# Turning the heads and the second layer norm with transposing transfers in a fused attention and recurrent-gate kernel

## The chip, the cores and the metric

One Trainium2 chip, all 8 cores, one launch. Every core runs the same program on its own share of the queries; no core speaks to another. The metric is the device time of the slowest core in microseconds. In the texts TensorE, DVE (VectorE), ScalarE (ACT in the profile), GpSimd (POOL) and SyncE (SP) are the engines of a core.

## The reference, cut to what matters

```python
# x: (8, 1024, 512) f32; 16 heads of 32; all weights 512x512 (in_proj 1536x512)
n = layernorm(x)
q, k, v = split(n @ in_proj.T)                 # causal attention over 1024 tokens
heads = softmax(mask(q k / sqrt(32))) v        # (8, 1024, 512)
x = x + heads @ out_proj.T                     # the output projection
y = layernorm(x)                               # the second layer norm
c = in_c
for t in range(8):                             # the leading axis is the time of the recurrence
    f, i = sigmoid(y[t] @ wf.T + c @ uf.T + bf), sigmoid(y[t] @ wi.T + c @ ui.T + bi)
    g = tanh(y[t] @ wc.T + c @ uc.T + bc)
    c = f * c + i * g
x = x + tanh(y @ wo.T + c @ uo.T + bo)
```

## The kernel before

Core number `core` owns every eighth token: 128 queries (NQ) in each of 8 batches. It computes the keys and values of all 1024 tokens of a batch itself. Values of high precision travel as two f16 halves, a high and a low one ("split"), and a product is made of three passes of TensorE (`three_pass`).

The attention part is one long list of steps, `TIMELINE`, written out by hand in `timeline()`. Each engine (SyncE too) runs through the same list and takes the stages that it has a function for, so the list is the order of work on every engine's queue. The list is made of groups n (8 batches x 4 groups of 4 heads) with 8 units u each. A unit computes 128 keys' scores, exponentials and, three units later, their product with the values. Beside them stand steps for coming groups: keys of group n + 2 in units 0 to 2, values of the next batch in units 3 to 6, the row maxima of group n + 1 (`max_chunk`, the first in unit 1), the layer norm of the batch after the next, the splitting of the recurrence's weights (`piece_...`).

Transfers are issued by SyncE alone. `keys_low(n + 2, 1)` in unit 3 issues 12 transfers from kstage to ks (which stack the halves for the scores), each of 64 KB; `queries_low(b + 1)` in unit 0 of a batch's second group (g = 1) issues 12 from qstage to qs. The lines are 635 and 644. PSUM has three work banks that are used in turn (`take(use)` waits until the one that is used again has been read).

The output of attention of batch b - 1 is finished during batch b, by the table `TAIL`: stage to (g, u). heads_norm divides by the sums; heads_high and heads_low split it into `parts` (ScalarE line 1116, DVE line 1483); heads_turn makes eight transposes of 128x128 into a PSUM bank (line 799, through `turn_parts`), and ScalarE copies the bank to `turned` (line 1128); project_out multiplies by the output weights (`w_o1`, line 788); add_own adds the residual to give x1 (line 1498), which SyncE stores (line 670); then the second layer norm, its split and its turning in the same way. SyncE stores `turned` to DRAM as x2 (line 674), and the recurrence reads it back. Within a unit the steps of `TAIL` stand ahead of the values' product of that unit and behind its keys and values_in steps. For the last batch the same steps are put between the gate steps of the recurrence's first time step.

The wait of a max_chunk for the stacked keys is:

```python
                if k == 0:
                    pe.wait_ge(k_stacked, 16 * STACK_DMAS * (n + 1))
```

Of the kernel before, what the change touches and what calls it, by code (L numbers as in the profile page):

```python
# [18 lines left out]
ACT = mybir.ActivationFunctionType  # L19
AX_X = mybir.AxisListType.X  # L20
F32 = mybir.dt.float32
F16 = mybir.dt.float16
# [4 lines left out]
P = 128  # L27
# [49 lines left out]

TAIL = {"heads_norm": (0, 6), "heads_high": (0, 7), "heads_low": (1, 0), "heads_turn": (1, 1), "project_out": (1, 2),  # L80
        "add_own": (1, 6), "ln2_stats": (1, 7), "ln2_apply": (2, 0), "ln2_high": (2, 0), "ln2_low": (2, 1),
        "ln2_turn": (2, 2)}

# [50 lines left out]
def timeline():  # L134
# [3 lines left out]
    def add(*step):  # L138
        steps.append(step)
# [83 lines left out]
    for n in range(GROUPS):  # L223
        b, g = divmod(n, NG)
        for u in range(UNITS):
# [35 lines left out]
            if (g, u) == (1, 0) and b + 1 < B:  # L261
                add("queries_low", b + 1)
            for stage, at in TAIL.items():
                if b and (g, u) == at:
# [27 lines left out]

    last_tail = [(stage, B - 1) for stage in TAIL]

# [38 lines left out]
def work_uses():  # L333

    uses = {}
    for stage, *at in TIMELINE:
        if stage in ("first_turn", "queries", "max_rows", "heads_turn", "project_out", "ln2_turn", "output_x", "output_c",
                     "piece_reduce", "piece_scale") or \
                stage in ("keys", "values_in") and at[-1] == 1:
            key = (stage, *(at[:-1] if stage in ("keys", "values_in") else at))  # L340
            uses[key] = len(uses)
    return uses


USE = work_uses()
FILLED_BY = list(USE)


def build(nc, a):
    with ExitStack() as ctx:  # L350
        ctx.enter_context(nc.allow_non_contiguous_dma(reason="means and scales of 8 tokens a partition"))

        def sb(name, shape, dt):
            return ctx.enter_context(nc.sbuf_tensor(name, shape, dt))

        def sem(name):
            return ctx.enter_context(nc.semaphore(name))
# [40 lines left out]
        parts = sb("parts", [P, HL, E], F16)  # L398
        turned = sb("turned", [P, HL, EC, NQ], F16)
# [89 lines left out]
        parts_high, parts_done, turned_done = sem("parts_high"), sem("parts_done"), sem("turned_done")  # L489
        own_loaded, x1_done, x1_stored = sem("own_loaded"), sem("x1_done"), sem("x1_stored")  # L490
        var2_done, eps2_added, rstd2_done, x2_normed, x2_stored = sem("var2_done"), sem("eps2_added"), sem("rstd2_done"), sem("x2_normed"), sem("x2_stored")
# [11 lines left out]
        def bank_of(use):  # L503
            return WORK + use % WORK_BANKS

        def work(use):
            return ps[:, bank_of(use), :]
# [22 lines left out]
        def run(stages):  # L530
            for stage, *at in TIMELINE:
                if stage in stages:
                    stages[stage](*at)
# [9 lines left out]
        def _(sp):  # L543
# [21 lines left out]
            def load_piece(k):  # L565

                i = k % PIECES
                if k >= 2:
                    sp.wait_ge(piece_topped, min(k - 1, PIECES))
                if k - 2 >= PIECES:  # L570
                    sp.wait_ge(piece_done, k - 1 - PIECES)
                sp.dma_start(piece_v[:, k % 2], a["w_ff"][i // EC, i % EC]).then_inc(piece_loaded[k % 2], 16)
# [83 lines left out]
            def piece_low(i):  # L656
                sp.wait_ge(piece_done, i + 1)
                sp.dma_start(ff_dram[i // EC, :, :, i % EC, :], piece_parts[:, i % 2]).then_inc(piece_stored[i % 2], 16)  # L658
                if PIECES + i + 2 < 2 * PIECES:
                    load_piece(PIECES + i + 2)  # L660

            def heads_norm(b):

                if b:
                    sp.wait_ge(x1_done, b)
                sp.dma_start(x_own[:, :], a["x_own"][b]).then_inc(own_loaded, 16)
# [3 lines left out]
                sp.dma_start(x1_dram[b], x1[:, :]).then_inc(x1_stored, 16)  # L670

            def ln2_turn(b):
                sp.wait_ge(turned_done, 2 * b + 2)
                sp.dma_start(x2_dram[b], turned[:, :, :, :].rearrange("p l e q -> p (l e q)")).then_inc(x2_stored, 16)

            def load_ff(part):
# [39 lines left out]
            def output(b):  # L716
# [4 lines left out]
                 "second_loads": second_loads, "token_stats": token_stats, "token_moments": moments_out,  # L721
                 "moments_in": moments_in, "load_chunk": load_chunk, "keys_low": keys_low,
                 "queries_low": queries_low, "masks": masks, "piece_top": piece_top, "piece_low": piece_low,
                 "heads_norm": heads_norm, "add_own": add_own,
                 "ln2_turn": ln2_turn, "load_ff": load_ff, "load_x2": load_x2, "output": output})
            sp.wait_ge(out_stored, 16 * B)


        @block.tensor
        def _(pe):  # L730
            def take(use):

                if use < WORK_BANKS:
                    return
                stage, *at = FILLED_BY[use - WORK_BANKS]
                if stage == "first_turn":
                    pe.wait_ge(first_turned[at[0] % 2], at[0] // 2 + 1)
                if stage == "keys":
                    pe.wait_ge(k_done, 2 * at[0] + at[1] + 1)
                if stage == "queries":  # L740
                    pe.wait_ge(q_done, at[0] + 1)
                if stage == "values_in":
                    pe.wait_ge(v_done, at[0] * TT + at[1] + 1)
                if stage == "max_rows":
                    pe.wait_ge(max_in, at[0] + 1)
                if stage == "heads_turn":
                    pe.wait_ge(turned_done, 2 * at[0] + 1)
                if stage == "project_out":
                    pe.wait_ge(x1_done, at[0] + 1)
                if stage == "ln2_turn":  # L750
                    pe.wait_ge(turned_done, 2 * at[0] + 2)
                if stage == "output_x":
                    pe.wait_ge(zx_done, at[0] + 1)
                if stage == "piece_reduce":
                    pe.wait_ge(ff_rowed, 1)
                if stage == "piece_scale":
                    pe.wait_ge(ff_scaled, 1)
# [36 lines left out]
            def turn_parts(use, part):  # L794
                bank = work(use).bitcast(F16)
                for l in range(HL):
                    for e in range(EC):
                        at = (l * EC + e) * P
                        last = nc.tensor.transpose(bank[:, at:at + P], part(l, e), ident16[:, :])
                last.then_inc(work_ready, 1)  # L800
# [122 lines left out]
                                                stop=(u, h, l) == (UNITS - 1, HG - 1, HL - 1), skip_group_check=True)  # L923
                last.then_inc(values_done, 1)

            def turn(use, count):

                take(use)
                pe.wait_ge(parts_done, count)
                turn_parts(use, lambda l, e: parts[:, l, e * P:(e + 1) * P])  # L930

            def heads_turn(b):
                turn(USE["heads_turn", b], 2 * b + 1)

            def ln2_turn(b):
                turn(USE["ln2_turn", b], 2 * b + 2)

            def project_out(b):
                use = USE["project_out", b]
                take(use)  # L940
                pe.wait_ge(turned_done, 2 * b + 1)
                pe.wait_ge(w_done, 4)
                three_pass(work(use), lambda l, e: turned[:, l, e, :], lambda l, e: w_o1[:, l, e, :],
                           True, True).then_inc(work_ready, 1)
# [42 lines left out]
            def output_c():  # L987
# [3 lines left out]
                for e in range(EC):  # L991
# [4 lines left out]
                last.then_inc(work_ready, 1)  # L996

            run({"first_turn": first_turn, "queries": queries, "keys": keys, "values_in": values_in, "max_chunk": max_chunk,
                 "max_rows": max_rows, "scores": scores, "values": values, "heads_turn": heads_turn,
                 "ln2_turn": ln2_turn, "project_out": project_out, "gate_x": gate_x, "gate_c": gate_c,  # L1000
                 "output_x": output_x, "output_c": output_c, "weight_tops": weight_tops, "piece_reduce": piece_reduce,
                 "piece_scale": piece_scale})

# [2 lines left out]
        def _(act):  # L1006
            def filled(use):
                act.wait_ge(work_ready, use + 1)
# [103 lines left out]
            def split(count):  # L1112

                if count > 1:
                    act.wait_ge(turned_done, count - 1)
                nc.scalar.activation(parts[:, 0], normed[:, :], ACT.Copy).then_inc(parts_high, 1)

            def heads_high(b):
# [3 lines left out]
            def ln2_high(b):  # L1122
                act.wait_ge(x2_normed, b + 1)
                split(2 * b + 2)

            def turn(use):
                filled(use)
                nc.scalar.activation(turned[:, :, :, :].rearrange("p l e q -> p (l e q)"), work(use).bitcast(F16), ACT.Copy
                                     ).then_inc(turned_done, 1)

            def heads_turn(b):
                if b:
                    act.wait_ge(x2_stored, 16 * b)
                turn(USE["heads_turn", b])

            def ln2_turn(b):

                act.wait_ge(x1_done, b + 1)
                turn(USE["ln2_turn", b])

            def piece_high_part(i):
                k = PIECES + i
# [26 lines left out]
            def output(b):  # L1169
                act.wait_ge(pre_done, b + 1)  # L1170
                if b >= 2:
# [3 lines left out]
            run({"masks": masks, "first_high": first_high_, "first_copy": first_copy,  # L1175
                 "weight_split": weight_split, "chunk_high": chunk_high, "queries": queries, "keys": keys,
                 "values_in": values_in, "max_rows": max_rows, "scores": scores, "heads_copy": heads_copy,
                 "heads_high": heads_high, "ln2_high": ln2_high, "heads_turn": heads_turn, "ln2_turn": ln2_turn,
                 "piece_high": piece_high_part, "gate_c": gate_c, "output_x_copy": output_x_copy, "output": output})


# [477 lines left out]
```

## Time and profile before

| | us |
|---|---|
| median of 2 runs | 866.06 (865.77 to 866.36) |
| the profiled execution, its own time | 865.65 |
| its span on the slowest core (core 0) | 863.8 |
| spans of the 8 cores | 851.9 to 863.8 |
| granted clock of TensorE, mean | 0.963 to 0.971 |

The span runs from the first to the last instruction of a core. The rest of the execution's time, 1.85 us, lies around it. A batch of attention takes about 77 us; attention ends at about 710 us, and the recurrence ends the span.

### The profile page before, as it was taken

Reading aid. Unit: us, or ns where it says so; the run is one execution under the profiler, and the core shown is the slowest. Engines: PE = TensorE matmul, PEld = TensorE weight load, DVE = VectorE, ACT = ScalarE, POOL = GpSimd, SP = SyncE. Lnnn points to the kernel's source line nnn. Section 1 sums busy time; section 2 is a strip of 40 time slices with the busy share of each in tenths; the row PEclk is TensorE's granted clock in tenths of the full one; section 3 lists DMA queues with packets and bytes.
Section 4 is the critical chain, followed back from the end, with each engine's and each line's share of the span. In section 5 each row is a group of like instructions: output and inputs, shape, how many; then the busy total and the mean of one; then the engine's idle time right before and its main releaser. Section 6 shows DMA issues by size and latency. Waiting matters only on the chain.

```text
span 863.8 us, 21208 instructions; the slowest of 8 cores (851.9 to 863.8 us)
## 1 busy us (share of the span) xinstructions
PE 746.2 (86%) x8343; PEld 479.2 (55%) x8343; DVE 546.2 (63%) x1226; ACT 463.8 (54%) x940; POOL 382.1 (44%) x372
## 2 busy tenths in 40 slices
PE   0569589899899879989988988999888898999992
PEld 0344255455456445545644554555544477999991
DVE  5775866885784878488757847674535514344347
ACT  3323445655665646566757756676646553223223
POOL 6314634964764656377457636752423330000002
PEclk9979799999999999999999999999989999999997
DMA  8626166656466464656565663644835700300002
GB/s 257 206 50 196 27 176 176 186 148 178 137 219 185 114 184 136 188 153 198 165 188 156 190 186 104 175 114 117 296 76 175 228 15 14 124 2 2 2 3 98
DMA packets 74658, 119.71 MB, mean 139 GB/s; under 512 B 26176, under 2 KB 37440, under 8 KB 72512
## 3 DMA queue, kind: packets, MB, share of 16 engines
q1 hardware_dynamic: 74560, 118.37, 46.6%
q8 instruction: 66, 1.08, 0.5%
q14 instruction: 32, 0.26, 0.1%
HBM read 75.28 MB, written 14.74 MB: 104 GB/s over the span
## 4 chain that ended last, share of the span: by engine, by line
PE 41%; SPq 18%; DVE 13%; DMA 10%; POOL 8%; issue 6%; ACT 3%; DVEq 0%; ACTq 0%; POOLq 0%
PE ps L788 32%; SPq L635 12%; POOL xn L1273 3%; SPq L644 3%; POOL pt L1280 3%; DMA piece<-in_w_ff 3%; PE ps L921 3%; DMA ks<-kstage 2%; PE ps L903 2%; PE ps L866 2%; DMA moments<-moments_dram 1%; DVE xt L1416 1%; DMA xt<-in_x_t 1%; SPq L658 1%; POOL token_moments L1253 1%
## 5 line engine op out<-in xcount | busy, mean ns | idle before, releaser
L1280 POOL TENSOR_TENSOR pt<-p,pt 128x512 f16<-128x512 f32 (+7 forms) x256 | 204.4, 806 | 263.7 <-ACT p L1100 263.1
L788 PE MATMUL ps<-xn,w_in 128*128 128x512 f16 (+1 forms) x1152 | 222.5, 341 | 2.0 <-DVE xn L1360 1.8
L1454 DVE CUSTOM_DVE_ANT_0 unmaxed<-ps,mask_q 128x512 bf16<-128x512 f32 x192 | 130.6, 687 | 135.5 <-PE ps L866 92.9
L788 PE MATMUL ps<-w_in,xn 128*128 128x512 f16 x768 | 187.3, 383 | 1.6 <-DVE xn L1425 1.6
L1097 ACT ACTIVATE pt<-ps,exp_scale 128x512 f16<-128x512 f32 (+7 forms) x256 | 128.0, 500 | 101.2 <-PE ps L905 101.1
L788 PEld LDWEIGHTS ps<-xn,w_in 128*128 128x128 f16 x1152 | 96.6, 102 | 81.5 <-issue 13.1
L1100 ACT ACTIVATE p<-ps,exp_scale 128x512 f32<-128x512 f32 (+7 forms) x256 | 128.2, 501 | 10.6 <-POOL pt L1280 10.5
L921 PEld LDWEIGHTS ps<-v,pt 128*128 128x128 f16 x2048 | 94.8, 98 | 48.4 <-issue 3.8
L788 PEld LDWEIGHTS ps<-w_in,xn 128*128 128x128 f16 x768 | 68.6, 98 | 83.7 <-issue 15.4
L921 PE MATMUL ps<-v,pt 128*128 128x65 f16 x2048 | 105.0, 194 | 0.8 <-POOL pt L1280 0.3
L903 PE MATMUL ps<-qs,ks 128*128 128x128 f16 (+7 forms) x1024 | 78.8, 197 | 6.9 <-ACT qs L1083 6.5
L1157 ACT ACTIVATE xs<-ps,gate_bias,gate_scale 128x128 f32<-128x128 f32 x96 | 36.9, 453 | 80.1 <-PE ps L788 80.1
L788 PE MATMUL ps<-v,xn 128*128 128x128 f16 x1152 | 68.4, 219 | 0.0
L788 PE MATMUL ps<-kstage,w_in 128*128 128x128 f16 x1152 | 68.3, 219 | 0.0
L866 PE MATMUL ps<-ks,qs 96*128 96x512 f16 x128 | 49.6, 391 | 20.7 <-DMA ks<-kstage 19.7
L788 PEld LDWEIGHTS ps<-v,xn 128*128 128x128 f16 x1152 | 65.4, 98 | 0.2
L788 PEld LDWEIGHTS ps<-kstage,w_in 128*128 128x128 f16 x1152 | 65.3, 98 | 0.2
L1076 ACT ACTIVATE v<-ps 128x512 f16<-128x512 f32 x64 | 39.1, 611 | 47.2 <-PE ps L788 47.2
L903 PEld LDWEIGHTS ps<-qs,ks 128*128 128x128 f16 x1024 | 52.7, 98 | 21.2 <-ACT qs L1083 15.3
L1263 POOL TENSOR_TENSOR xt<-xt,moments 128x1024 f32<-128x1024 f32 x25 | 59.8, 2394 | 9.6 <-DMA moments<-moments_dram 5.7
L1295 POOL TENSOR_TENSOR pt<-pt,xt 128x512 f32<-128x512 f32 x4 | 6.0, 1503 | 129.3 <-ACT xt L1173 129.3
L1273 POOL TENSOR_TENSOR xn<-xt,xn 128x1024 f16<-128x1024 f32 x25 | 57.6, 2304 | 0.0
(140 smaller groups left out, 941.8 us busy)
## 6 DMA issues: line engine op xcount, KB each, us to landing
ks<-kstage SPq DMA_DIRECT2D x384, 64.0 KB, 2.0
piece<-in_w_ff SPq DMA_DIRECT2D x64, 256.0 KB, 4.2
xt<-in_x_t SPq DMA_DIRECT2D x26, 512.0 KB, 4.9
xs<-in_x_nat SPq DMA_DIRECT2D x24, 512.0 KB, 6.1
ff_dram<-piece_parts SPq DMA_DIRECT2D x32, 256.0 KB, 3.2
moments<-moments_dram SPq DMA_DIRECT2D x7, 1024.0 KB, 7.3
pt<-in_x_nat SPq DMA_DIRECT2D x8, 512.0 KB, 8.8
xn<-ff_dram SPq DMA_DIRECT2D x4, 1024.0 KB, 10.5
```

The lines of the kernel that those rows point to most:

```text
L635: sp.dma_start(ks_v[r * D:(r + 1) * D, n % K_SLOTS, h], kstage_v[h * D:(h + 1) * D, l]).then_inc(k_stacked, 16)
L788: last = nc.tensor.matmul(out, lhs(x, e), rhs(y, e), start=start and e == 0 and k == 0, stop=stop and e == EC - 1 and k == len(PASSES) - 1 ...
L866: nc.tensor.matmul(ps[:, MAXB + count % 2, :], qs[0:3 * D, b % 2, g, h, :], ks_v[0:3 * D, n % K_SLOTS, h, 0:HALF], start=True, stop=True). ...
L903: nc.tensor.matmul(bank[:, h, 0:NQ - u * OWN], ks_v[:, n % K_SLOTS, h, u * P:(u + 1) * P], qs[:, b % 2, g, h, u * OWN:NQ], start=h == 0, s ...
L921: last = nc.tensor.matmul(bank[:, h], pt_v[:, u, l, h, :], v_v[:, b % 2, u, g * HG + h, :], start=(u, h, l) == (0, 0, 0), stop=(u, h, l) = ...
L1076: nc.scalar.activation(v_v[:, b % 2, t, :, 0:D], work(use).rearrange("p (h d) -> p h d", h=H), ACT.Copy).then_inc(v_high, 1)
L1097: nc.scalar.activation(pt_v[:, u, 0, :, u * OWN:NQ], bank, ACT.Exp, scale=exp_scale[:, 0:1])
L1100: nc.scalar.activation(p32[:, count % 2, :, 0:columns], bank, ACT.Exp, scale=exp_scale[:, 0:1]).then_inc(exp_done, 1)
L1263: nc.gpsimd.tensor_tensor(chunk_at(b, e), chunk_at(b, e), moments_v[:, 0], ALU.subtract).then_inc(centered, 1)
L1273: nc.gpsimd.tensor_tensor(xn_v[:, b % 2, 1, e], chunk_at(b, e), xn_v[:, b % 2, 0, e], ALU.subtract).then_inc(xn_done, 1)
L1280: nc.gpsimd.tensor_tensor(pt_v[:, u, 1, :, u * OWN:NQ], p32[:, count % 2, :, 0:NQ - u * OWN], pt_v[:, u, 0, :, u * OWN:NQ], ALU.subtract). ...
L1454: nc.vector.tensor_tensor_reduce(unmaxed[:, count % 2], ps[:, MAXB + count % 2, :], mask_q[:, half * HALF:(half + 1) * HALF], 1.0, MASKED, ...
```

## The change

heads_turn and ln2_turn leave TensorE and ScalarE. In their place SyncE issues one transposing transfer from `parts` to `turned` in each step. `turned_done` is now raised by the transfer, by 16. project_out moves from unit 2 to unit 3 of the group. In ln2_turn SyncE waits for its own transfer before it stores `turned` as x2. The two stages no longer take a PSUM bank.

```diff
-TAIL = {..., "heads_turn": (1, 1), "project_out": (1, 2),
+TAIL = {..., "heads_turn": (1, 1), "project_out": (1, 3),
...
+            def turn(count):
+
+                sp.wait_ge(parts_done, count)
+                sp.dma_start_transpose(turned[:, :, :, :].rearrange("p l e q -> p (l e) q"),
+                                       parts[:, :, :].rearrange("p l e -> p (l e)")).then_inc(turned_done, 16)
+
+            def heads_turn(b):
+                if b:
+                    sp.wait_ge(x2_stored, 16 * b)
+                turn(2 * b + 1)
...
             def ln2_turn(b):
-                sp.wait_ge(turned_done, 2 * b + 2)
+                sp.wait_ge(x1_done, b + 1)
+                turn(2 * b + 2)
+                sp.wait_ge(turned_done, 16 * (2 * b + 2))
                 sp.dma_start(x2_dram[b], turned[:, :, :, :].rearrange("p l e q -> p (l e q)")).then_inc(x2_stored, 16)
...
-            def turn(use, count):
-
-                take(use)
-                pe.wait_ge(parts_done, count)
-                turn_parts(use, lambda l, e: parts[:, l, e * P:(e + 1) * P])
...
             def project_out(b):
                 use = USE["project_out", b]
                 take(use)
-                pe.wait_ge(turned_done, 2 * b + 1)
+                pe.wait_ge(turned_done, 16 * (2 * b + 1))
...
             def split(count):
 
                 if count > 1:
-                    act.wait_ge(turned_done, count - 1)
+                    act.wait_ge(turned_done, 16 * (count - 1))
...
-            def turn(use):
-                filled(use)
-                nc.scalar.activation(turned[:, :, :, :].rearrange("p l e q -> p (l e q)"), work(use).bitcast(F16), ACT.Copy
-                                     ).then_inc(turned_done, 1)
```

## Rows read from the trace of the kernel before

**Rows 1.** The page's engines: busy us (share of the span) x instructions.

```profile
PE 746.2 (86%) x8343; PEld 479.2 (55%) x8343; DVE 546.2 (63%) x1226; ACT 463.8 (54%) x940; POOL 382.1 (44%) x372
```

**Rows 2.** Stretches: length, busy us (instructions) by engine, granted clock, DMA share, GB/s.

```profile
187.00:264.00 77.00, 71.68 (x750) 41.52 (x748) 55.29 (x124) 48.43 (x99) 45.89 (x45) 1.00 0.56 167
```

**Rows 3.** TensorE's waits: who waited for whom, us in total, times, longest.

```profile
PE ps L866 <- DMA ks<-kstage: 19.7, 11, 5.2
...
PE ps L799 <- DVE parts L1483: 10.5, 6, 2.5
...
PE ps L903 <- ACT qs L1083: 6.5, 7, 1.1
```

**Rows 4.** Timeline of SyncE's queue, first tail: start us, us, what.

```profile
200.19 7.76 SPq L644 DMA_DIRECT2D qs<-qstage  x12
...
226.05 0.33 SPq L562 DMA_DIRECT2D xt<-in_x_t  x1
226.42 0.43 SPq L674 DMA_DIRECT2D x_dram<-turned  x1
226.95 8.21 SPq L635 DMA_DIRECT2D ks<-kstage  x12
```

**Rows 5.** Timeline of TensorE, first tail; idle before it in brackets.

```profile
201.87 2.75 PE L788 MATMUL ps<-w_o,turned 128*128 128x512 f16 x12
...
206.62 0.41 PE L921 MATMUL ps<-v,pt 128*128 128x65 f16 x8
...
219.04 0.39 PE L866 MATMUL ps<-ks,qs 96*128 96x512 f16 x1 [0.98 <-DMA ks<-kstage]
...
224.18 0.61 PE L799 MATMUL ps<-ident,parts 128*128 128x128 f16 x8 [1.49 <-DVE parts L1483]
...
238.03 0.38 PE L866 MATMUL ps<-ks,qs 96*128 96x512 f16 x1
...
240.21 1.46 PE L788 MATMUL ps<-xn,w_in 128*128 128x512 f16 x6
```

**Rows 6.** The tile turned: durations in ns, minimum, median, maximum.

```profile
L1128 ACT ACTIVATE turned<-ps x16: 1023/1023/1064, 200.1 to 733.1; 128x1024 f16<-128x1024 f16 x16
```

**Rows 7.** The page's DMA issues: count, KB each, median us to landing.

```profile
ks<-kstage SPq DMA_DIRECT2D x384, 64.0 KB, 2.0
...
ff_dram<-piece_parts SPq DMA_DIRECT2D x32, 256.0 KB, 3.2
...
xn<-ff_dram SPq DMA_DIRECT2D x4, 1024.0 KB, 10.5
...
x_dram<-x SPq DMA_DIRECT2D x8, 256.0 KB, 2.3
x_dram<-turned SPq DMA_DIRECT2D x8, 256.0 KB, 5.6
```

**Rows 8.** Timelines of SyncE and TensorE, sixth and seventh tail.

```profile
585.82 8.56 SPq L644 DMA_DIRECT2D qs<-qstage  x12
...
592.17 2.75 PE L788 MATMUL ps<-w_o,turned 128*128 128x512 f16 x12
...
596.92 0.41 PE L921 MATMUL ps<-v,pt 128*128 128x65 f16 x8
...
663.82 0.42 SPq L666 DMA_DIRECT2D x_own<-in_x_own  x1
...
666.17 2.75 PE L788 MATMUL ps<-w_o,turned 128*128 128x512 f16 x12
```

**Rows 9.** Timeline of TensorE around its longest wait for keys.

```profile
629.22 0.61 PE L866 MATMUL ps<-ks,qs 96*128 96x512 f16 x1 [5.18 <-DMA ks<-kstage]
...
633.42 1.62 PE L788 MATMUL ps<-xn,w_in 128*128 128x512 f16 x6
```

**Rows 10.** Timeline of the last batch's tail, DVE and TensorE.

```profile
716.19 0.69 DVE L1483 TENSOR_TENSOR parts<-normed,parts 128x512 f16<-128x512 f32 x1
...
719.48 0.81 PE L788 MATMUL ps<-w_o,turned 128*128 128x512 f16 x3
```

More of the change, by code:

```diff
@@ L75 @@
 SIGMOID_HALF = (0.5, 0.5, 1.0)
-TAIL = {"heads_norm": (0, 6), "heads_high": (0, 7), "heads_low": (1, 0), "heads_turn": (1, 1), "project_out": (1, 2),
+TAIL = {"heads_norm": (0, 6), "heads_high": (0, 7), "heads_low": (1, 0), "heads_turn": (1, 1), "project_out": (1, 3),
         "add_own": (1, 6), "ln2_stats": (1, 7), "ln2_apply": (2, 0), "ln2_high": (2, 0), "ln2_low": (2, 1),
@@ L336, in work_uses @@
     for stage, *at in TIMELINE:
-        if stage in ("first_turn", "queries", "max_rows", "heads_turn", "project_out", "ln2_turn", "output_x", "output_c",
+        if stage in ("first_turn", "queries", "max_rows", "project_out", "output_x", "output_c",
                      "piece_reduce", "piece_scale") or \
@@ L723, in _ @@
                  "queries_low": queries_low, "masks": masks, "piece_top": piece_top, "piece_low": piece_low,
-                 "heads_norm": heads_norm, "add_own": add_own,
+                 "heads_norm": heads_norm, "heads_turn": heads_turn, "add_own": add_own,
                  "ln2_turn": ln2_turn, "load_ff": load_ff, "load_x2": load_x2, "output": output})
@@ L745, in take @@
                     pe.wait_ge(max_in, at[0] + 1)
-                if stage == "heads_turn":
-                    pe.wait_ge(turned_done, 2 * at[0] + 1)
                 if stage == "project_out":
                     pe.wait_ge(x1_done, at[0] + 1)
-                if stage == "ln2_turn":
-                    pe.wait_ge(turned_done, 2 * at[0] + 2)
                 if stage == "output_x":
@@ L924, in values @@
                 last.then_inc(values_done, 1)
-            def turn(use, count):
-                take(use)
-                pe.wait_ge(parts_done, count)
-                turn_parts(use, lambda l, e: parts[:, l, e * P:(e + 1) * P])
[L932 to L936, printed above, removed]
             def project_out(b):
@@ L998, in _ @@
             run({"first_turn": first_turn, "queries": queries, "keys": keys, "values_in": values_in, "max_chunk": max_chunk,
-                 "max_rows": max_rows, "scores": scores, "values": values, "heads_turn": heads_turn,
-                 "ln2_turn": ln2_turn, "project_out": project_out, "gate_x": gate_x, "gate_c": gate_c,
+                 "max_rows": max_rows, "scores": scores, "values": values, "project_out": project_out, "gate_x": gate_x, "gate_c": gate_c,
                  "output_x": output_x, "output_c": output_c, "weight_tops": weight_tops, "piece_reduce": piece_reduce,
@@ L1124, in ln2_high @@
                 split(2 * b + 2)
-            def turn(use):
-                filled(use)
-                nc.scalar.activation(turned[:, :, :, :].rearrange("p l e q -> p (l e q)"), work(use).bitcast(F16), ACT.Copy
-                                     ).then_inc(turned_done, 1)
[L1131 to L1139, printed above, removed]
             def piece_high_part(i):
@@ L1177, in _ @@
                  "values_in": values_in, "max_rows": max_rows, "scores": scores, "heads_copy": heads_copy,
-                 "heads_high": heads_high, "ln2_high": ln2_high, "heads_turn": heads_turn, "ln2_turn": ln2_turn,
+                 "heads_high": heads_high, "ln2_high": ln2_high,
                  "piece_high": piece_high_part, "gate_c": gate_c, "output_x_copy": output_x_copy, "output": output})
```

## The prediction

> **What bounds the kernel now.** I read four views in this order. The table of engines first [rows 1]: TensorE is busy for 86% of the span, so it is the engine to follow. The stretches next [rows 2]: in a batch of 77 us (32 units of about 2.4 us) TensorE works for 71.7 and stands for 5.3. So a microsecond of TensorE work taken out can be worth a microsecond, and one put between its instructions costs one. Then what TensorE waits for [rows 3]: two items matter here, 19.7 us for the stacking transfers of the keys (ks) and 10.5 us for the halves (parts) that the transposes read. The last view is the order on SyncE's queue [rows 4]. It is the one that decides. SyncE issues all transfers, in order, at some 0.65 us each: 12 of the queries hold it for 7.76 us, 12 of the keys for 8.21 us. The change puts two more steps into this queue. What I want from every view is therefore who stands behind whom on SyncE, and how long TensorE can go on meanwhile.
>
> **Durations taken out.** Eight transposes on TensorE take 0.61 us [rows 5], the copy on ScalarE 1.02 us [rows 6]. There are 16 of each, 14 of them (seven batches, two each) in the attention part. ScalarE is no bound, so its 16.4 us are worth nothing by themselves. TensorE's transposes are worth 0.61 us each at most, and with them go the waits of 10.5 us in all [rows 3], since DVE's halves are no longer waited for by TensorE. That is the whole possible gain: 16 x 0.61 + 10.5 = 20.3 us. The banks of PSUM that the transposes held come free as well; no row shows TensorE waiting for a ScalarE copy of turned, so I take nothing for them.
>
> **The new transfer.** The trace has no transposing transfer. It moves 256 KB. The nearest rows [rows 7]: from SBUF, 64 KB land 2.0 us after issue, 256 KB in 2.3 (x1), 3.2 (piece_parts) and 5.6 (turned itself). The last is issued right behind a load of xt (226.05, 226.42 in [rows 4]), which is where the second new transfer will stand; the first follows the small transfers of the queries. I take 3.2 us for the first (X1) and 5.6 us for the second (X2), as if turning cost nothing beside moving. The lower bound of both is 2.0, the upper 10.5, the slowest landing listed, of 1 MB. The Trainium skill, "VectorE: DVE Perf Modes", section "The three transpose paths", speaks against this change: 390 ns for a 128x128 block of two-byte values on TensorE, 1309 ns by the DMA's crossbar. An estimate from that page is 8 x 1.309 = 10.5 us if eight blocks go one after another, which is the slow rival below. The Trainium skill, "DMA: Bandwidth & Descriptors", section "Latency and other measured facts", has 261 GB/s for a transposing DMA; by that 256 KB would be 1.0 us of moving, and X1 would stay near its row. No row of this trace shows either.
>
> **Stall 1, heads (units 1 to 3 of a batch's second group).** On SyncE heads_turn comes right behind queries_low, which belongs to unit 0 of this group. In the first batch shown the 12 query transfers end at 200.19 + 7.76 = 208.0 [rows 4], long after the parts are ready. The turned heads are therefore there at 208.0 + X1. TensorE now projects at the end of unit 3's step, where the values instruction of 206.62 stands; without the transposes and without the projection before it (201.87 to about 204.5, 2.6 us) it arrives there at 206.62 - 2.6 - 0.6 = 203.4 [rows 5]. It waits 4.6 us + X1. It then takes 2.6 us for the projection and goes on as from 206.62 before: later by 208.0 + X1 + 2.6 - 206.6 = X1 + 4.0. The wait of 0.98 us for ks at 219.04 [rows 5] swallows a part: X1 + 3.0. One unit of delay for the projection (about 2.4 us) doesn't cover it. The same sum in the sixth batch: the queries end at 585.82 + 8.56 = 594.4, the instruction stood at 596.92 [rows 8]: later by X1 + 0.1. The four between, from the same pairs of rows, give X1 + 2.4, 1.6, 1.6 and 0.7. Together 9.4 + 6 x X1 = 28.6 us. In the seventh there are no queries in the queue: SyncE is free at 663.82 + 0.42 = 664.2, and TensorE, whose projection began at 666.17, will want the heads at 666.17 + 4.75 - 2.6 - 0.6 = 667.7 [rows 8]. The 3.5 us between hide X1. There 2 x 0.61 us are gained and a wait for parts, taken at 1.3 as it was 1.49 in the first batch: -2.5 us.
>
> **Stall 2, second layer norm (unit 2 of the third group).** Here SyncE issues the transposing transfer and then stands on its completion, because the store of turned to DRAM follows. Behind this wait are that store and keys_low of unit 3, the 12 transfers ks<-kstage. In the trace before they began at 226.95, just behind the store at 226.42, and were issued until 235.16 [rows 4]; the last began some 0.6 us before that and landed 2.0 later [rows 7], at 236.6; the first reader on TensorE was at 238.03 [rows 5]. The slack was 1.4 us. Now all this moves by X2, and TensorE waits for it at unit 1 of the fourth group. What TensorE gained before (the transposes, the parts wait of 1.49 at 224.18) doesn't help, since the chain over SyncE is later than TensorE. The loss is X2 less the slack; the slacks of six batches are 1.4, 1.9, 1.6, 0.4, 1.6 and 0 (there it waited 5.18 us already [rows 9]), 6.9 in all. 6 x 5.6 - 6.9 = 26.7 us. In the seventh batch no keys follow.
>
> **Clock after the stalls.** After TensorE's one long wait, 5.18 us, the granted clock was down from 2.4 to 1.2 GHz for some microseconds (a matmul of 0.61 us in place of 0.38), and the same instructions that took 238.03 to 241.67, 3.6 us, took 629.22 to 635.04, 5.8 us [rows 5, 9]: 2.2 us lost. Twelve waits of 4 to 8 us would lose 12 x 2.2 = 26.4 us, less some 5.1 us that this wait and two shorter ones in the same places (2.85 and 2.51 us) cost already: +21.3 us. With shorter stalls it would be less.
>
> **Tail.** The last parts are ready at 716.88, and the projection began at 719.48 [rows 10]. With X1 it can begin at 720.1; the 0.61 us of the second transpose go. Zero. If the transfer takes 10.5 us, this stage costs 8 us more.
>
> **What the stalls swallow.** While TensorE stands, DVE, ScalarE and GpSimd catch up, and small waits at group ends become shorter. Those for the shift rows (qs) come to 6.5 us [rows 3]. Not all of them lie behind one of the two places, but other small ones do; I take -5 us, between 0 and 10.
>
> **Sum.** 28.6 - 2.5 + 26.7 + 21.3 + 0 - 5 = 69.1 us. On the profiled execution's own time, 865.65 (span 863.8 and 1.85 around it), 934.8; the median of the runs is 0.4 above that execution: 935 us.
>
> **Rivals.**
> *Slow turning.* The eight blocks go one after another, and a transfer lands after 10.5 us. Stall 1 grows by 6 x 7.3, stall 2 by 6 x 4.9, the seventh batch and the tail by 15: 935 + 88 = 1023 us. For it: no row shows such a transfer's landing. Against it: the page counts 16 DMA engines to a core, over which one transfer can spread. Chance 0.18. The figure of 1309 ns in the Trainium skill, "VectorE: DVE Perf Modes", section "The three transpose paths", would come to this case.
> *Only the first stall.* The keys' chain has more slack than I count, or stall 1 gives SyncE the time back: 28.6 - 2.5 + 10.7 for the clock - 5 = +32, 897 us. Chance 0.17. The same with X1 = X2 = 2.0 and a smaller loss of clock is about 895.
> *Hidden, and faster.* The transfers land before anyone needs them, and TensorE keeps the 20.3 us: 845 us, 2.4% faster. It decides at one point: the turned heads must have landed by 203.4 in the first batch. SyncE is in the query transfers until 208.0, so it would need these to be issued some 7 us sooner. Chance 0.03.
> *Little happens.* Both transfers land in 2 us and SyncE works ahead of what I read, so that losses and gains cancel: within 2% of 866 us (about what a measurement of this kernel can tell from no change). Chance 0.07.
> My forecast has 0.55. The range runs from 890, below both small cases, to 1025, which takes in the slow rival at its bound of 10.5 us; what is left out is the last case, the faster one and half of the slow one. Faster by over 2%: 0.03; within 2%: 0.07; slower: 0.90.
>
> **What would show it.** In the changed profile: TensorE waits for a DMA turned<-parts at project_out, 4 to 8 us, six times, least in the sixth batch and hardly in the seventh; its waits for ks are 4 to 7 us at the fourth group; SyncE stands on its own transfer at ln2_turn; the waits for parts are gone; DVE, ScalarE and GpSimd are idle longer, none busier; windows of a batch are 85 to 92 us long in place of 77, with the granted clock at 0.90 or so. A landing time of the new transfer far from 3 to 6 us would make the sum wrong in proportion, twelve times over. It would also be wrong if the issue of a transposing transfer itself held SyncE for long, or if waits at other places swallow more than 5 us.

## The result and the profile after

The changed kernel takes 950.5 us (median of 11 runs) where the kernel before takes 868.3 (10 runs, the ones above among them). The ratio is 1.0943, 95% interval 1.0902 to 1.0985: slower by 9.4%, some 82 us. The forecast was 935, range 890 to 1025. Of the executions of both kernels those in which one die ran at a lower clock are left out of the ratio.

The page's engines for core 5 of the changed kernel, the longest one, from which all rows of this kernel below are taken. They answer to [rows 1] (busy us, share of the span, instructions):

```profile
span 947.0 us, 20936 instructions; the slowest of 8 cores (933.7 to 947.0 us)
PE 760.9 (80%) x8215; PEld 477.0 (50%) x8215; DVE 546.5 (58%) x1226; ACT 449.2 (47%) x924; POOL 385.2 (41%) x372
```

TensorE has 128 matmuls fewer (16 x 8 transposes, 9.8 us by their 0.61 us of [rows 5]) and is busy 14.7 us longer. So the rest of its work, the same matmuls as before, took 24.5 us more. The clock accounts for that: the mean granted clock of this core is 0.926, against 0.966 before. DVE and GpSimd are busier by 0.3 and 3 us, ScalarE is 15 us less busy. TensorE's waits, which answer to [rows 3]:

```profile
PE ps L797 <- issue: 52.2, 9, 8.4
PE ps L875 <- DMA ks<-kstage: 38.5, 11, 13.5
...
PE ps L912 <- ACT qs L1079: 8.3, 7, 2.0
...
PE ps L912 <- ACT p L1096: 6.3, 6, 1.5
```

Line 797 is the matmul helper. Eight of its nine waits, 52.0 us, stand before a projection. They are put down to "issue", so the view names no transfer for them; the timeline below shows that the transfer's landing ends them. Here a wait named "issue" is a wait for a transfer. The 10.5 us for parts have gone, the waits for ks have grown from 19.7 to 38.5. Worked out from these: +52.2 - 10.5 + 18.8 + 14.7 busy = 75.2 of the 83.2 us by which the span is longer. The rest is many small waits.

The stretches, which answer to [rows 2] (length, busy us by engine, granted clock, DMA share, GB/s), each one batch:

```profile
199.00:287.00 88.00, 74.29 (x733) 41.71 (x731) 57.26 (x122) 46.07 (x97) 46.30 (x45) 0.94 0.56 156
287.00:380.00 93.00, 75.14 (x708) 41.37 (x705) 59.99 (x134) 47.24 (x99) 44.61 (x44) 0.91 0.51 140
```

From one projection to the next it is 85 to 95 us, where it was 74 to 82. SyncE's queue in the first tail, which answers to [rows 4]:

```profile
197.35 8.41 SPq L644 DMA_DIRECT2D qs<-qstage  x12
205.81 1.35 SPq L665 DMA_TRANSPOSE turned<-parts  x1
...
207.88 7.91 SPq L635 DMA_DIRECT2D ks<-kstage  x12
...
231.84 0.33 SPq L562 DMA_DIRECT2D xt<-in_x_t  x1
232.26 2.02 SPq L665 DMA_TRANSPOSE turned<-parts  x1
237.37 0.34 SPq L687 DMA_DIRECT2D x_dram<-turned  x1
237.81 7.34 SPq L635 DMA_DIRECT2D ks<-kstage  x12
```

and TensorE in the same stretch and in four later places, which answer to [rows 5, 8, 9, 10]:

```profile
209.08 4.46 PE L797 MATMUL ps<-w_o,turned 128*128 128x512 f16 x12 [7.15 <-issue]
...
246.67 0.59 PE L875 MATMUL ps<-ks,qs 96*128 96x512 f16 x1 [3.96 <-DMA ks<-kstage]
...
704.30 0.61 PE L875 MATMUL ps<-ks,qs 96*128 96x512 f16 x1 [13.50 <-DMA ks<-kstage]
...
747.07 5.12 PE L797 MATMUL ps<-w_o,turned 128*128 128x512 f16 x12 [6.07 <-issue]
...
800.52 5.28 PE L797 MATMUL ps<-w_o,turned 128*128 128x512 f16 x12 [3.62 <-issue]
```

Read together: the transfer is issued at 205.81, the moment the 12 query transfers are out, and the projection starts at 209.08, 3.27 us later. TensorE had stood there for 7.15 us. SyncE's second transfer goes out at 232.26, the store behind it only at 237.37, and the key transfers at 237.81; that is the stop of 5.1 us on its own transfer. The projection's 12 matmuls then take 4.46 us where they took 2.75: this is the slow clock behind a wait. In the third batch, where TensorE stood for 7.68 us, the granted clock from 387.4 to 391.0 is 0.50 of full speed, the lower of the two levels. The landing of a first (heads) transfer, behind the small query transfers, of the third batch:

```profile
L665 SPq DMA_TRANSPOSE turned<-parts x1: 1267/1267/1267, 387.5 to 387.5; - x1
...
DMA to landing us min/median/max: 3.1/3.1/3.1
```

### The profile page after: what moved, and what is told of

It is laid out like the page before. It is cut to its first block, busy times and chain, and to the rows that moved or that the text cites. A ratio compares the mean times of both kernels' runs of the same rounds, so it can differ in the third digit from the quotient of the medians.

```text
span 946.2 us, 20936 instructions; the slowest of 8 cores (933.7 to 947.0 us)
## 1 busy us (share of the span) xinstructions
PE 764.2 (81%) x8215; PEld 478.2 (51%) x8215; DVE 544.2 (58%) x1226; ACT 449.6 (48%) x924; POOL 386.3 (41%) x372
## 3 DMA queue, kind: packets, MB, share of 16 engines
q8 instruction: 65, 1.06, 0.5%
## 4 chain that ended last, share of the span: by engine, by line
PE 45%; SPq 13%; DVE 12%; issue 10%; DMA 10%; POOL 8%; ACT 3%; DVEq 0%; ACTq 0%; POOLq 0%
PE ps L797 36%; SPq L635 10%; DMA turned<-parts 4%; PE ps L930 3%; POOL xn L1254 3%; POOL pt L1261 3%; DMA ks<-kstage 2%; DVE xt L1397 2%; PE ps L912 2%; PE ps L875 2%; DMA moments<-moments_dram 1%; ACT p L1096 1%; PE ps L880 1%; DMA moments_dram<-token_moments 1%; ACT pt L1093 1%
## 5 line engine op out<-in xcount | busy, mean ns | idle before, releaser
L1261 POOL TENSOR_TENSOR pt<-p,pt 128x512 f16<-128x512 f32 (+7 forms) x256 | 208.6, 822 | 348.3 <-ACT p L1096 348.2
L797 PE MATMUL ps<-xn,w_in 128*128 128x512 f16 (+1 forms) x1152 | 228.7, 347 | 2.0 <-DVE xn L1341 1.8
L797 PE MATMUL ps<-w_in,xn 128*128 128x512 f16 x768 | 185.2, 379 | 1.6 <-DVE xn L1406 1.6
L797 PEld LDWEIGHTS ps<-xn,w_in 128*128 128x128 f16 x1152 | 98.2, 103 | 85.7 <-issue 20.3
L797 PE MATMUL ps<-w_o,turned 128*128 128x512 f16 x96 | 39.8, 599 | 48.8 <-issue 48.8
L1059 ACT ACTIVATE kstage<-ps 128x512 f16<-128x512 f32 x64 | 38.3, 598 | 65.4 <-DMA ks<-kstage 44.8
```

The source lines that it names most:

```text
L797: last = nc.tensor.matmul(out, lhs(x, e), rhs(y, e), start=start and e == 0 and k == 0, stop=stop and e == EC - 1 and k == len(PASSES) - 1 ...
L1059: nc.scalar.activation(kstage_v[:, 0, half * HALF:(half + 1) * HALF], work(use), ACT.Copy).then_inc(k_high, 1)
L1261: nc.gpsimd.tensor_tensor(pt_v[:, u, 1, :, u * OWN:NQ], p32[:, count % 2, :, 0:NQ - u * OWN], pt_v[:, u, 0, :, u * OWN:NQ], ALU.subtract). ...
```

## Experiments

Eleven kernels in three groups. The kernels of one group ran on one chip beside the kernel before; its median was 867 us in the first group, 877 and 878 in the others, so only ratios are compared between groups. The changed kernel itself was in none of the groups, so a difference of a point or two between its 1.0943 and a ratio below also compares chips. The chips do differ: in the trace of projection_late, on the second group's chip, TensorE of the longest core was busy for 770.7 us with the matmuls that took 746.2 in the kernel before, at a mean granted clock of 0.931.

**1. Each half alone.** `turned_done` is split in two semaphores, and one of the two stages goes back to eight transposes and a ScalarE copy.

```diff
-    heads_turn, ln2_turn: sp.dma_start_transpose(turned, parts)
+    heads_only: ln2_turn on TensorE and ScalarE again
+    ln2_only:   heads_turn on TensorE and ScalarE again
```

> Only the heads are turned by a transfer, the second layer norm by TensorE and ScalarE as before; the projection stays one unit later. Queue theory (the losses come from who stands behind whom on SyncE): the eight waits of project_out stay (7 to 8 us in the first five batches, 3.5 in the sixth), with their clock; the waits of 4 us for ks at the fourth group go. Loss of about 45 to 55 us, some 915 us. Rival, any turning transfer costs the same wherever it stands: half of the loss, about 908 us, and the ks waits remain at half their number.

> Only the second layer norm is turned by a transfer, the heads by TensorE and ScalarE; the projection one unit later. Queue theory: no wait at project_out, ks waits of 3 to 5 us at the fourth group and one long one of over 10 us remain, with their clock: loss of 25 to 40 us, some 900 us; together with heads_only the losses add up to about 82. Rival (the two interact, the second stall is only a consequence of the first): 870 to 880 us.

Measured: heads_only 920.0 us, ratio 1.0618 (1.0577 to 1.066); ln2_only 897.6 us, 1.0355 (1.0282 to 1.0428). The excesses add up to 9.7%, the change itself has 9.4%. (The four runs of ln2_only lie between 889.6 and 900.5 us, which is 2.6 to 3.8%.) So the two stalls are separate and nearly additive, and the second isn't a consequence of the first. In heads_only TensorE's waits are

```profile
PE ps L818 <- issue: 45.9, 9, 8.5
PE ps L829 <- DVE parts L1523: 12.3, 6, 2.6
...
PE ps L896 <- DMA ks<-kstage: 8.9, 5, 4.1
```

and in ln2_only

```profile
PE ps L896 <- DMA ks<-kstage: 43.1, 13, 13.3
```

The heads' transfer makes the waits at the projection, the second norm's makes those for the keys. The heads cost more (6.2%) than half; the rival of equal costs falls.

**2. The heads' transfer ahead of the queries.**

```diff
-    unit (1, 0): queries_low (12 transfers)    unit (1, 1): heads_turn
+    unit (1, 1): heads_turn, then the 12 transfers of the queries
```

> Both turned by transfers, but SyncE issues the transfer of the heads ahead of the 12 query transfers instead of behind them. Queue theory: the heads have landed before TensorE wants them, the waits at project_out fall under 1 us in the first six batches, the ks waits stay: 900 to 910 us. Rival (a transposing transfer is slow or disturbs others by itself): the waits at project_out shrink little, and the time stays above 935 us.

Measured: 925.9 us, ratio 1.07 (1.0658 to 1.0743). Better by 2.4 points, but not the 900 to 910 us that I expected, and the projection still waits 3.1 to 4.8 us in the first five batches, where I expected under 1. SyncE's queue in the third batch, with the new place of the transfer:

```profile
376.49 0.58 SPq L581 DMA_DIRECT2D xt<-in_x_t  x1
377.16 0.40 SPq L639 DMA_DIRECT2D moments<-moments_dram  x1
377.61 0.43 SPq L691 DMA_DIRECT2D x_own<-in_x_own  x1
378.08 0.58 SPq L677 DMA_DIRECT2D ff_dram<-piece_parts  x1
378.76 0.56 SPq L591 DMA_DIRECT2D piece<-in_w_ff  x1
379.42 2.90 SPq L519 DMA_TRANSPOSE turned<-parts  x1
382.41 8.45 SPq L663 DMA_DIRECT2D qs<-qstage  x12
```

and what the tile's view says of that one transfer:

```profile
L519 SPq DMA_TRANSPOSE turned<-parts x1: 2898/2898/2898, 379.4 to 379.4; - x1
...
DMA to landing us min/median/max: 7.3/7.3/7.3
```

The expectation missed because the transfer left one queue and met another. It is issued 8 us sooner, but right behind five transfers of 256 to 1024 KB (xt, moments, x_own, ff_dram, piece, whose landings take 3.3 to 6.4 us by their medians in this run). It takes 2.9 us to issue in place of 1.27 and lands after 7.3 us in place of 3.1. In the changed kernel the 12 small query transfers, 8 us long, stand between these loads and the turning transfer. The DMA engines were busy then too (share 1.06 from 383.0 to 387.4), so that they had emptied isn't shown. What is shown is how much was being moved: 254 GB/s in those 4.4 us, 351 GB/s in the 3.6 us behind the issue in heads_first. The waits at the projection fall from 52.2 to 24.8 us, and those for ks rise from 38.5 to 51.4:

```profile
PE ps L896 <- DMA ks<-kstage: 51.4, 15, 13.3
PE ps L818 <- issue: 24.8, 8, 4.8
```

**3. The store behind the keys.** SyncE issues the second transfer, goes on with the 12 key transfers of the next unit, and only then waits and stores.

```diff
-    unit (2, 2): transfer, wait, store          unit (2, 3): keys_low
+    unit (2, 2): transfer                       unit (2, 3): keys_low, wait, store
```

> Both turned by transfers, but SyncE waits for the second one and stores it only behind the 12 key transfers of the next unit. Queue theory: the keys are late by the issue of the turning transfer alone (1.3 us), the ks waits at the fourth group fall from 4 to 0 to 1.5 us; project_out waits stay at 7 to 8 us: 915 to 925 us. Rival (the keys are late because their transfers queue behind the turning one in the DMA engines): ks waits stay at 3 us or more and the time above 940 us.

Measured: 919.9 us, ratio 1.0636 (1.0577 to 1.0695), as the queue theory has it. The waits:

```profile
PE ps L818 <- issue: 46.3, 9, 7.5
PE ps L896 <- DMA ks<-kstage: 21.1, 11, 8.6
```

The ks waits are back near the 19.7 of [rows 3]; the sixth batch's is 8.6 us, still 3.4 above the one before. In the timeline the keys start 0.1 us behind the transfer instead of after its landing:

```profile
234.11 2.34 SPq L519 DMA_TRANSPOSE turned<-parts  x1
236.56 7.49 SPq L654 DMA_DIRECT2D ks<-kstage  x12
244.10 0.58 SPq L704 DMA_DIRECT2D x_dram<-turned  x1
```

**4. All three places at once** (heads first, projection in unit 5, store later), **and the same from ScalarE's queue** (the queries in their old place, both transfers issued by ScalarE).

```diff
-    "project_out": (1, 3)
+    "project_out": (1, 5)
-    sp.dma_start_transpose(...)        # scalar_queue alone
+    act.dma_start_transpose(...)
```

> Both turned by transfers; the heads' transfer is issued ahead of the query transfers, the projection stands in unit 5 instead of 3, the second store behind the key transfers of the next unit. Queue theory: the heads' transfer lands 5.5 to 9 us after issue, as with the heads first, but the projection now comes some 5 us later, so its waits fall under 1 us; ks waits at the fourth group 0 to 1.5 us. What is gained then is TensorE's 20 us for transposes and parts, less what SyncE's two issues of 1.3 us cost: 850 to 875 us. Rival (the loss lies in SyncE's and the DMA queues' load as a whole, not in places): 890 us or more.

> As the version with all three moved, but both turning transfers are issued from ScalarE's queue, and the queries keep their place. ScalarE is no bound, and its issue of 1.3 us takes the place of a copy of 1.0. Queue theory: no turning transfer stands behind or ahead of SyncE's work any more, so ks waits are as in the kernel before, project_out waits zero: 845 to 860 us. Rival (ScalarE waits for DVE's halves in order, and the exponentials behind it come late): 870 us or more with new waits of TensorE for ScalarE.

Measured: all_moved ratio 1.0104 (1.0073 to 1.0134); scalar_queue 1.0022 (0.9995 to 1.0049). Nearly all of the 9.4% is undone by order and place alone, on SyncE's own queue too (all_moved by two runs). The gain of up to 20 us did not come in either, so both expectations missed on that side. In scalar_queue TensorE still waits 10.1 us at projections, 4.6 of them in the seventh batch and 3.6 in the last. For all_moved the view of TensorE's waits shows where it went:

```profile
PE ps L896 <- DMA ks<-kstage: 32.8, 13, 7.7
...
PE ps L818 <- issue: 5.5, 4, 3.6
```

The projection hardly waits (0.7 us in the first six batches), but now the keys of unit 3 stand behind the turning transfer and the queries, and TensorE waits for them at unit 1 of the third group (4.2 to 5.6 us in three batches). So moving the heads' transfer ahead passed a part of the wait on to the keys.

**5. Turning or moving.** The same kernel as the change, with plain copies of `parts` into `turned` in the same places. It leaves the turning out, so what is projected isn't the heads' transpose.

```diff
-    sp.dma_start_transpose(turned, parts)
+    sp.dma_start(turned, parts)
```

> The changed kernel with both transfers made plain copies of the same 256 KB (leaves the turning out, so the projection and the recurrence work on unturned halves). If turning costs nothing beside moving: 945 to 952 us, landing at 2 to 3 us in quiet places. If the turning itself is the loss (its issue of 1.3 us, its landing of 3.2 us): each of 16 transfers is some 2 us sooner, 915 to 925 us.

Measured: ratio 1.0745 (1.0688 to 1.0802). Neither end of what I expected: 7.5 of the 9.4 points come from having a transfer of 256 KB in these two places. The other 2 are put down to the turning itself, with the caution on chips given above. The copy of the third batch's heads, against 1267 ns and 3.1 us above:

```profile
L516 SPq DMA_DIRECT2D turned<-parts x1: 545/545/545, 390.3 to 390.3; - x1
...
DMA to landing us min/median/max: 2.4/2.4/2.4
```

**6. The projection's place.** One unit later in the kernel before; and two units later still in the changed kernel.

```diff
-    before:  "project_out": (1, 2)          after: "project_out": (1, 3)
+    projection_late: (1, 3)                 projection_two_later: (1, 5)
```

> The kernel before with one part of the change alone: the projection in unit 3 in place of 2, all turning by TensorE and ScalarE. Nothing waits for it, DVE's sum stands in unit 6: 863 to 868 us. Rival (the later projection pushes DVE's sum and the second norm back, or takes the bank from the values): 872 us or more, the waits for parts longer.

> The changed kernel with the projection two units later still (unit 5), nothing else. If TensorE merely arrives too early for the heads' transfer, the waits at project_out fall by two units' 4.2 us each, to some 3 to 4 us in five batches and none in the sixth, the last stays at 3.6: ratio 1.05 to 1.06. Rival (the lateness of SyncE passes on through the keys whatever TensorE does in between): the ks waits grow by what project_out's fall, and the ratio stays above 1.08.

Measured: projection_late 1.0018 (0.9989 to 1.0047), no cost. projection_two_later 1.0458 (1.0413 to 1.0503). The waits at the projection fall from 52.2 to 9.5 us, the ks waits don't grow:

```profile
PE ps L896 <- DMA ks<-kstage: 31.5, 8, 13.0
...
PE ps L818 <- issue: 9.5, 5, 3.6
```

The ratio is a little better than the 1.05 to 1.06 expected. So lateness at the projection isn't passed on; it is a plain wait. In the third to fifth batch it was 7.7, 8.3 and 8.4 us and is now 1.3, 1.9 and 2.5: two units of later use took some 6 us away, 3 us a unit, more than the 4.2 us that I had put down for both. The one unit of the change was too little by two to three. The 3.6 us of the last batch, which has no such units, stay.

**7. A version that wins, if any.** From ScalarE's queue as in 4, but the heads of the last two batches and the last second norm by TensorE; and only the second norm of seven batches by transfer from ScalarE.

```diff
+    BY_TRANSFER = (6, 7)     # scalar_not_last: batches whose heads, second norm go by transfer
+    BY_TRANSFER = (0, 7)     # scalar_ln2, projection in unit 2
```

> As the version on ScalarE's queue (projection in unit 5, store behind the key transfers), but the heads of the last two batches and the last second norm are turned by TensorE again. That removes the waits of 4.6 and 3.6 us at project_out and the slow clock behind them: ratio to the kernel before 0.985 to 0.995. Rival (those waits were covered by the recurrence's own chain): 1.000 to 1.005, as without this edit.

> Only the second layer norm of seven batches is turned by a transfer, issued from ScalarE's queue, its store behind the next key transfers; the heads and the last batch by TensorE, projection in unit 2. TensorE loses 7 x 0.6 us of transposes and the parts waits of 1.2 to 2.5 us in five batches; nothing waits for this transfer but a store: ratio 0.985 to 0.995. Rival (what TensorE gains turns into longer waits for ks, since SyncE's queue of key transfers is as late as before): 0.997 to 1.003, with ks waits 1 to 2 us longer each.

Measured: scalar_not_last 873.2 us beside 877.8 on the same chip, ratio 0.9959 (0.993 to 0.9988); scalar_ln2 1.0008 (0.9979 to 1.0037). The first is the fastest version seen, 0.4% faster than the kernel before, less than the 0.5 to 1.5% expected. The second shows why little is to be had. The waits for parts of seven batches are gone there, and TensorE waits elsewhere instead:

```profile
PE ps L899 <- DMA ks<-kstage: 20.5, 10, 6.5
...
PE ps L936 <- ACT qs L1116: 9.8, 7, 2.6
```

against 19.7 and 6.5 in [rows 3]. The waits for another of ScalarE's results, o_raw, are 3.3 us where they were 0.2. The 4 us of transposes and the 8 us of parts waits that it takes from TensorE in the attention part were not worth their length.

## Why the prediction was right, and where it was off

**What bounds.** The reading that SyncE's order decides, and TensorE's stalls pay, is borne out: moving steps on SyncE and the projection takes 8.4 of the 9.4 points away (all_moved), with the same transfers.

**X1 and X2.** X1 was taken as 3.2 us and measured 3.1 to 3.2 in the six batches with queries; X2 was 5.6 and measured 5.0 to 5.9 in five, 8.3 in the sixth. The slow rival's 10.5 us is not what these transfers take on SyncE. The Trainium skill, "VectorE: DVE Perf Modes", section "The three transpose paths", gives 1309 ns for one block. The estimate of the prediction, that eight blocks take eight times as long, is not borne out: all eight landed in 3.1 us.

**Stall 1.** The first batch: 7.15 us waited, 4.6 + 3.2 = 7.8 worked out. The sixth: 3.47 and 3.9. The place and the reason were right in six batches; over the six the working gives 38.2 us of waits (28.6, and 0.6 for each pair of transposes gone, and the 6.0 us of ks waits that they replace), measured 42.3. Two things were off. In the fourth and fifth the working gives 6.6 and 4.5 us, and TensorE waited 8.34 and 8.38. It compares the two queues at their old distance, and the distance had changed. The fourth batch, TensorE's last wait for keys and SyncE's queries, before and after:

```profile
434.10 0.39 PE L866 MATMUL ps<-ks,qs 96*128 96x512 f16 x1 [2.21 <-DMA ks<-kstage]
434.26 8.62 SPq L644 DMA_DIRECT2D qs<-qstage  x12
...
468.29 0.39 PE L875 MATMUL ps<-ks,qs 96*128 96x512 f16 x1 [1.46 <-DMA ks<-kstage]
471.04 8.08 SPq L644 DMA_DIRECT2D qs<-qstage  x12
```

TensorE leaves this wait 8.8 us before the queries are out in the kernel before, and 10.8 us in the changed one (8.4 and 10.9 in the fifth batch). In the fifth its matmuls ran at the slow clock behind that wait before (0.61 us) and no longer do (0.39), which brings it to the projection sooner still. And the seventh batch was taken as hidden, -2.5 us; it waited 6.07 us, and that step failed. The transfer was issued there at 738.64, behind six loads of v<-x_dram, and landed 8.3 us later:

```profile
L665 SPq DMA_TRANSPOSE turned<-parts x1: 2306/2306/2306, 738.6 to 738.6; - x1
...
DMA to landing us min/median/max: 8.3/8.3/8.3
```

I had seen SyncE free in time, and had not asked which loads had just been issued.

**Stall 2.** The six waits were 3.96, 4.41, 3.08, 4.23, 3.96 and 13.50 us, 33.1 together; before, only the sixth had one (5.18), so they grew by 28. The term of 26.7 us is what is lost beyond TensorE's own gains in the stretch. These gains (a transpose and a parts wait a batch, some 10 us in all) should have become part of the waits, which gives 37 us. Five waits were at the low end of the 4 to 7 us I named or below it; the sixth grew by 8.3, its X2, as its slack was zero. 4.9 of the missing 9 us are on SyncE: behind its own transfer it issued the twelve keys in 7.3 to 7.5 us (7.34 from 237.81 on), where it took 7.7 to 8.5 before (8.21 in [rows 4]). That the issue would take as long as before was assumed without a word. The rest is the next point but one.

**Clock.** 21.3 us worked out, 24.5 measured by busy time. Mis-sized, as fourteen waits brought the clock down, not twelve: the seventh batch and the tail were left out. The price of one, 2.2 us, held: (24.5 + 5.1) / 14 = 2.1. In the tail the wait is 3.62 us where it was 2.54 for parts, much as worked out, but the projection behind it took 5.28 us where 2.75 are normal; the term of zero missed that.

**What the stalls swallow.** Taken as -5 us; this step failed, in sign. The waits for qs rose from 6.5 to 8.3 us, those for o_raw from 0.2 to 3.3, and those for ScalarE's exponentials (p) from 0.4 to 6.3. The largest of these in the third batch:

```profile
410.50 0.32 PE L912 MATMUL ps<-qs,ks 128*128 128x80 f16 x4 [1.54 <-ACT p L1096]
...
430.31 0.39 PE L875 MATMUL ps<-ks,qs 96*128 96x512 f16 x1 [3.08 <-DMA ks<-kstage]
```

The first stands where the second norm's transposes stood, and the time in it is no longer left for the wait for keys: the small waits took over part of stall 2 instead of shrinking. The missing transposes alone don't bring them about. In ln2_only and projection_two_later, which lack these too, TensorE waits 1.0 and 0.4 us for p; in store_later, where it stands 7 us at the projection ahead of them, 6.4 us. So they take the wait at the projection as well. Why ScalarE is late there isn't settled. Nor is it the whole of what stall 2 lacks, since in ln2_only, nearly without them, the six waits for keys come to 31.9 us, no more than here.

**The sum.** By waits and busy time the prediction's own working comes to +41.8 at the projection (38.2 and 3.6 in the tail), -10.5 for parts, +31 for ks, +11.5 busy, -5 others: 69. Measured are +52.2, -10.5, +18.8, +14.7 and +8.0: 83.2. The projection's waits were 10.4 us too small (the seventh batch, the fourth and the fifth), ks 12 too large, busy time 3 and the others 13 too small. So the total came within 14 us of the measured one partly because the ks term was off the other way; that is luck.

**The rivals.** Only the first stall: refuted by ln2_only (1.0355). Hidden and faster: its point of decision was met in all_moved and scalar_queue, where the projection waits 0.7 and 1.6 us in the first six batches, and yet the 20.3 us did not come. (The test is not a clean one: both versions have new waits elsewhere, for keys or in the last two batches.) The value that I gave to TensorE's transposes and parts waits was thus an upper bound that no version reached; the best got 3.6 us.

## What to carry to other kernels

Before a step is moved to an in-order DMA-issuing queue, list what stands ahead of it there and what will stand behind its wait; in this case moving these steps, with the same transfers in the same queue, undid 8.4 of 9.4 points. Place the use by the time at which the queue will issue the transfer and the time that it takes to land there, and let the issuing engine wait for its own transfer only after everything that others need. An early issue right behind large loads can be worth little: in heads_first it was issued 8 us sooner but took 7.3 us to land in place of 3.1.

## What the runs showed of the hardware

- A transposing transfer of 256 KB (128 x 1024 f16, SBUF to SBUF) held SyncE for 1.2 to 1.4 us and landed 3.0 to 3.4 us after issue in nine of the sixteen cases of the changed kernel, those with no large load right ahead; the plain copy of the same size took 0.5 us and mostly 2.3 to 2.4 us in such places. Turning added 0.7 us to each.
- Right behind large loads both times grow: 2.9 us of issue and 7.3 of landing in heads_first, 4.5 and 8.3 in the sixth batch of the changed kernel.
- Issued from ScalarE's queue while SyncE issues its own, the issue stays short (1.2 to 1.7 us in scalar_not_last) and the landing varies: 3.1 to 4.7 us in six of thirteen transfers, 7.3 in one, 9.3 to 12.9 in six. The heads of the third batch:

```profile
L522 ACTq DMA_TRANSPOSE turned<-parts x1: 1496/1496/1496, 369.1 to 369.1; - x1
...
DMA to landing us min/median/max: 11.1/11.1/11.1
```

- In these traces TensorE's waits for the transfer into turned carry no name but "issue", in plain_copy too, so it isn't the turning that hides it.
